# Side-by-side high and low weights in the router and the down product of a mixture-of-experts block

### What is the reference?

```python
probs = softmax(x @ router_w)
gates, idx = top_k(probs, 2);  gates = gates / sum(gates)
g = silu(einsum('bsd,edh->bseh', x, w_gate));  u = einsum('bsd,edh->bseh', x, w_up)
routed = einsum('bse,bsed->bsd', dense_g, einsum('bseh,ehd->bsed', g * u, w_down))
shared = silu(x @ ws_gate) * (x @ ws_up) @ ws_down
alpha = sigmoid(x @ sg_w + sg_b)
h = h + alpha * shared + (1 - alpha) * routed
```

### What was edited?

Seven things change. The router multiplies each of its three blocks of rows once, by 64 columns that hold the high and the low weights (32 each), and VectorE adds the halves as it reads the logits. The down product does the same with 384 columns, except for one block that needs the high half alone; ScalarE copies the second half, VectorE adds the first. The gate is multiplied into the hidden values and no longer into the result. TensorE's and VectorE's rounds are written out without loops, the experts are looked up in mid-round, and the next rows are transposed after the first up product. The rows in `routed` lie by token block, so that four rows of a partition are one piece of memory, and the output goes in 7 transfers where it went in 16. The zeros are written to `sorted_x` after the first weights.

```diff
@@ banks, transfers
-        def down_bank(j, last=False):
-            return bank[6 if last else 4][:, 0:D] if j == 2 else bank[7][:, j * D:(j + 1) * D]
+        def down_bank(j):
+            return bank[(7, 0, 1)[j]][:, 0:2 * D].rearrange("p (w d) -> p w d", w=2)
...
-                    row = 1 + (k * GROUPS + g) * GN
+                    rows = routed[1 + k * TILES * P:1 + (k + 1) * TILES * P, :].rearrange("(p t) d -> p t d", t=TILES)
                     sp.dma_start(back[k][:, g * GT:(g + 1) * GT, :],
-                                 routed[row:row + GN, :].rearrange("(t p) d -> p t d", p=P)).then_inc(s_back[g][k], 16)
-            for t in range(TILES):
...
+                                 rows[:, g * GT:(g + 1) * GT, :]).then_inc(s_back[g][k], 16)
+            parts = [(g * GT, g * GT + GT) for g in range(GROUPS - 1)] + [(t, t + 1) for t in range(TILES - GT, TILES)]
+            for a, b in parts:
...
@@ ScalarE
-                act.activation(lgT[:, g % 2, :], bank[6][0:ROUTER, :], ACT.Copy).then_inc(s_lgc, 1)
+                act.activation(lgT[:, g % 2, :], bank[6][0:2 * ROUTER, :], ACT.Copy).then_inc(s_lgc, 1)
...
+            def second_part(i, odd):
+                act.wait_ge(s_dest, i + 1)
                 for j in range(LANES):
-                    act.wait_ge(s_dn, LANES * i + (2, 2, 3)[j])
-                    act.activation(ys[:, odd, j, :], down_bank(j, last), ACT.Copy,
-                                   scale=slot_gate[:, odd, j:j + 1]).then_inc(s_ys, 1)
+                    act.wait_ge(s_dn, LANES * i + j + 1)
+                    act.activation(ys[:, odd, j, :], down_bank(j)[:, 1, :], ACT.Copy).then_inc(s_y2, 1)
@@ VectorE
-                dve.tensor_copy(lg[:, g * GT:(g + 1) * GT, :],
-                                bank[7][:, 0:GT * ROUTER].rearrange("p (t c) -> p t c", t=GT)[:, :, 0:EXPERTS + 1]
-                                ).then_inc(s_lgv, 1)
+                dve.tensor_reduce(lg[:, g * GT:(g + 1) * GT, :],
+                                  bank[7][:, 0:2 * GT * ROUTER].rearrange("p (t a c) -> p t c a", t=GT,
+                                                                          a=2)[:, :, 0:EXPERTS + 1, :],
+                                  AX.X, ALU.add).then_inc(s_lgv, 1)
...
+            def weighed_hidden(i, odd, j):
+                dve.wait_ge(s_si, LANES * i + j + 1)
+                dve.scalar_tensor_tensor(out=hs[:, j, :], in0=bank[2 + j][:, HID:2 * HID],
+                                         scalar=kept[:, odd, j, 1:2], in1=sgs[:, j, :], op0=ALU.mult,
+                                         op1=ALU.mult).then_inc(s_hs, 1)
...
+            def results(i, odd):
+                for j in range(LANES):
+                    dve.wait_ge(s_y2, LANES * i + j + 1)
+                    dve.tensor_tensor(ys[:, odd, j, :], down_bank(j)[:, 0, :], ys[:, odd, j, :],
+                                      ALU.add).then_inc(s_ys, 1)
+            def round_(i, more, odd):
+                dve.wait_ge(s_kept, i + 1)
+                weighed_hidden(i, odd, 0)
+                if i:
+                    places(i - 1, 1 - odd)
+                if more:
+                    low_rows(i + 1, 1 - odd)
+                weighed_hidden(i, odd, 1)
+                weighed_hidden(i, odd, 2)
+                if i:
+                    results(i - 1, 1 - odd)
...
-            with dve.Fori(1, ROUNDS // 2) as n:
...
+            for i in range(ROUNDS):
+                round_(i, i < ROUNDS - 1, i % 2)
@@ TensorE
-                for k, (x, w) in enumerate(pieces(x3t, wr, slice(0, ROUTER), slice(g * GN, (g + 1) * GN))):
-                    mm = pe.matmul(bank[6][0:ROUTER, :], w, x, start=k == 0, stop=k == 4)
+                for k, (a, b) in enumerate(((0, 0), (1, 0), (2, 2))):
+                    mm = pe.matmul(bank[6][0:2 * ROUTER, :], wr[:, b:b + 2, :].rearrange("p a r -> p (a r)"),
+                                   x3t[:, a, g * GN:(g + 1) * GN], start=k == 0, stop=k == 2)
...
+                if i >= 3:
+                    pe.wait_ge(s_ys, LANES * (i - 2))
...
-                    for n, (x, w) in enumerate(pieces(hsT, wdn, bass.ds(es[j] * D, D), slice(j * P, (j + 1) * P))):
-                        mm = pe.matmul(down_bank(j, not more), x, w, start=n == 0, stop=n == 4)
-                    mm.then_inc(s_dn, 1)
+                    elif more:
+                        pe.wait_ge(s_xlo, 2 * i + 4 + j)
+                    tok, cols, both = slice(j * P, (j + 1) * P), bass.ds(es[j] * D, D), down_bank(j)
+                    pe.matmul(both, hsT[:, 0, tok], wdn[:, 0:2, cols], start=True, stop=False)
+                    pe.matmul(both[:, 0, :], hsT[:, 1, tok], wdn[:, 0, cols], start=False, stop=False)
+                    pe.matmul(both, hsT[:, 2, tok], wdn[:, 2:4, cols], start=False, stop=True).then_inc(s_dn, 1)
+            def round_(i, more, odd, pair):
+                up(i, 0, experts[i][0], 1 - odd)
                 if more:
                     rows(i + 1, odd, pair)
-                up(i, 2, es[2], 1 - odd)
...
+                up(i, 1, experts[i][1], 1 - odd)
+                if more and i + 1 not in experts:
+                    look_up(i + 1, min(2, ROUNDS - 1 - i))
+                up(i, 2, experts[i][2], 1 - odd)
...
-            with pe.Fori(0, (ROUNDS - 3) // 4) as n:
...
+            for i in range(1, ROUNDS):
+                round_(i, i < ROUNDS - 1, (i + 1) % 2, (i + 1) // 2)
```

More of the change, by code:

```diff
@@ L98, in tower @@
         half_gb = sb("half_gb", [P, 1])
+        first_no = sb("first_no", [P, 1])
         lg = sb("lg", [P, TILES, EXPERTS + 1])
@@ L170, in tower @@
         pad = sb("pad", [P, 2, LANES])
-        slot_gate = sb("slot_gate", [P, 2, LANES])
         dest = sb("dest", [P, 2, LANES], I32)
@@ L178, in tower @@
         ys = sb("ys", [P, 2, LANES, D])
-        lgT = ys[0:ROUTER, :, :, :].rearrange("p a b c -> p (a b c)")[:, 0:2 * GN].rearrange("p (a n) -> p a n", a=2)
+        lgT = ys[0:2 * ROUTER, :, :, :].rearrange("p a b c -> p (a b c)")[:, 0:2 * GN].rearrange("p (a n) -> p a n", a=2)
         at_slot = xs[0:1, :, :, :].rearrange("p a b c -> p (a b c)")[:, 0:SLOTS * EXPERTS].rearrange(
@@ L254, in tower @@
         s_scat = [[sem(f"s_scat{k}{half}") for half in range(2)] for k in range(2)]
+        s_first = sem("s_first")
         s_no = sem("s_no")
@@ L274, in tower @@
         s_dn = sem("s_dn")
+        s_y2 = sem("s_y2")
         s_ys = sem("s_ys")
@@ L339, in _ @@
             sp.dma_start(ids[:, 0, :], windows[:, 2 * GN:3 * GN]).then_inc(s_win, 16)
-            sp.wait_ge(s_const, 1)
-            sp.dma_start(sorted_x.rearrange("(s p) d -> p s d", p=P),
-                         zero[:, :].unsqueeze(1).to_broadcast([P, SLOTS, ROW])).then_inc(s_zx, 16)
             sp.wait_ge(s_wlo, 2)
@@ L353, in _ @@
                     sp.dma_start(stage[:, j, :, :], w_gu[:, LANES * g + j, :, :]).then_inc(s_wst[j], 16)
+                if g == 0:
+                    sp.wait_ge(s_const, 1)
+                    sp.dma_start(sorted_x.rearrange("(s p) d -> p s d", p=P),
+                                 zero[:, :].unsqueeze(1).to_broadcast([P, SLOTS, ROW])).then_inc(s_zx, 16)
             sp.wait_ge(s_pv, 8 * GROUPS)
@@ L385, in _ @@
                 for k in range(2):
-                    row = 1 + (k * GROUPS + g) * GN
+                    rows = routed[1 + k * TILES * P:1 + (k + 1) * TILES * P, :].rearrange("(p t) d -> p t d", t=TILES)
                     sp.dma_start(back[k][:, g * GT:(g + 1) * GT, :],
-                                 routed[row:row + GN, :].rearrange("(t p) d -> p t d", p=P)).then_inc(s_back[g][k], 16)
-            for t in range(TILES):
[L390 to L393, removed]
+                                 rows[:, g * GT:(g + 1) * GT, :]).then_inc(s_back[g][k], 16)
+            parts = [(g * GT, g * GT + GT) for g in range(GROUPS - 1)] + [(t, t + 1) for t in range(TILES - GT, TILES)]
+            for a, b in parts:
+                sp.wait_ge(s_sum, 2 * ((b - 1) // GT) + 2)
+                sp.wait_ge(s_shr, b)
+                sp.dma_start(out[:, a * D:b * D].rearrange("p (t d) -> p t d", d=D), h[:, a:b, :]).then_inc(s_out, 16)
+            sp.wait_ge(s_out, 16 * len(parts))
         @block.gpsimd
@@ L473, in store @@
             def store(i, odd):
-                wait_apart(pool, s_dest, 2 * i + 2)
+                wait_apart(pool, s_dest, i + 1)
                 for j in range(LANES):
@@ L633, in gate @@
                 act.activation(sgs[:, j, :], bank[2 + j][:, 0:HID], ACT.Silu).then_inc(s_si, 1)
-            def results(i, odd, last=False):
-                act.wait_ge(s_dest, 2 * i + 2)
+            def second_part(i, odd):
+                act.wait_ge(s_dest, i + 1)
                 for j in range(LANES):
-                    act.wait_ge(s_dn, LANES * i + (2, 2, 3)[j])
-                    act.activation(ys[:, odd, j, :], down_bank(j, last), ACT.Copy,
-                                   scale=slot_gate[:, odd, j:j + 1]).then_inc(s_ys, 1)
```

(86 more changed lines are left out.)

### Where does the old version spend its time?

How to read it: one execution, slowest core, us unless ns; L and a number is a source line. 1 busy time by engine, 2 the same in 40 slices (tenths; PEclk the granted TensorE clock), 3 DMA queues, 4 the chain that set the end, 5 groups by cost and what they waited for, 6 DMA issues and landing times.

```text
span 297.6 us, 5508 instructions
## 1 busy us (share of the span) xinstructions
PE 272.3 (91%) x1700; PEld 243.2 (82%) x1701; DVE 181.7 (61%) x535; ACT 142.4 (48%) x321; POOL 121.2 (41%) x136
## 2 busy tenths in 40 slices
PE   1659999999999989999999998989989999999991
PEld 1648888988988967679989887979989999998890
DVE  2899797586387797487174221457565666553365
ACT  3338849647658642564031021336657575653200
POOL 0420673463462741002777773003554345546000
PEclk9999999999999999999999999999999999999998
DMA  5999223023023051000241223213433343111694
GB/s 145 326 260 193 92 55 107 0 58 104 1 64 97 2 170 68 3 1 9 74 133 67 80 81 95 66 42 88 110 99 93 93 109 106 53 55 63 192 307 155
DMA packets 25165, 29.14 MB, mean 98 GB/s; under 512 B 3176, under 2 KB 21179, under 8 KB 25143
## 3 DMA queue, kind: packets, MB, share of 16 engines
q1 hardware_dynamic: 21624, 21.76, 27.1%
q0 software_dynamic: 3408, 7.02, 6.9%
q10 hardware_dynamic: 110, 0.08, 0.1%
HBM read 16.38 MB, written 12.46 MB: 97 GB/s over the span
## 4 chain that ended last, share of the span: by engine, by line
PE 58%; DVE 11%; issue 9%; POOL 9%; DMA 6%; SPq 3%; ACT 2%; POOLq 1%; DVEq 0%; ACTq 0%
PE bank L1353 12%; POOL sorted_x L469 8%; PE bank L1371 7%; PE bank L1158 6%; PE bank L1165 5%; PE bank L1133 4%; PE bank L1117 4%; PE bank L1175 4%; DMA wgu<-routed 3%; PE bank L1131 2%; SPq L387 2%; PE bank L1220 2%; PE bank L1341 1%; PE bank L1343 1%; PE bank L1361 1%
## 5 line engine op out<-in xcount | busy, mean ns | idle before, releaser
L478 POOL DMA_INDIRECT routed<-ys,dest x39 | 38.0, 975 | 56.2 <-ACT ys L640 27.1
L1220 PE MATMUL bank<-x3t,wgu 128*128 128x512 f32 x240 | 58.8, 399 | 0.0
L1220 PEld LDWEIGHTS bank<-x3t,wgu 128*128 128x128 f32 x240 | 44.5, 188 | 10.5
L469 POOL DMA_INDIRECT sorted_x<-x,pos x32 | 32.6, 1019 | 29.7 <-DVE pos L960 20.2
L594 ACT ACTIVATE sg<-bank 128x512 f32<-128x512 f32 x24 | 14.4, 598 | 50.1 <-PE bank L1220 50.1
L781 DVE TENSOR_TENSOR hid<-bank,sg 128x512 f32<-128x512 f32 x24 | 16.6, 690 | 32.1 <-ACT sg L594 24.1
L1237 PE MATMUL bank<-wsdn,hid 128*128 128x192 f32 x192 | 32.3, 326 | 0.0
L1237 PEld LDWEIGHTS bank<-wsdn,hid 128*128 128x128 f32 x192 | 31.5, 190 | 0.5
L405 POOL TENSOR_TENSOR rstd<-var_eps,half_neg 128x4 f32<-128x4 f32 x12 | 12.8, 1068 | 43.4 <-DVE var_eps L687 43.4
L1029 DVE TENSOR_TENSOR hs<-bank,sgs 128x192 f32<-128x192 f32 x39 | 14.0, 358 | 21.7 <-ACT sgs L633 21.1
L418 POOL TENSOR_TENSOR wgu<-stage,wgu 128x768 fp32r<-128x768 f32 x12 | 21.9, 1853 | 9.7 <-DVE xt L716 9.5
(11 more groups left out here) (154 smaller groups left out, 516.7 us busy)
## 6 DMA issues: line engine op xcount, KB each, us to landing
stage<-w_gu_dram SPq DMA_DIRECT2D x12, 384.0 KB, 3.4
sorted_x<-zero SPq DMA_DIRECT2D x1, 3783.0 KB, 21.1
xs<-sorted_x SPq DMA_DIRECT2D x39, 97.0 KB, 2.0
wgu<-routed SPq DMA_DIRECT2D x8, 384.0 KB, 8.0
stage<-w_dn_dram SPq DMA_DIRECT2D x4, 384.0 KB, 4.5
out_dram<-h SPq DMA_DIRECT2D x16, 96.0 KB, 2.1
ids<-windows_dram SPq DMA_DIRECT2D x4, 198.0 KB
routed<-ys,dest POOLq DMA_INDIRECT x39, 2.3
```

What stands on the lines that cost most here:

```text
L469: pool.indirect_dma_start(out=sorted_x, out_offset=bass.IndirectOffsetOnAxis(ap=pos[:, k, t:t + 1].bitcast(U32), axis=0), in_=x3[:, t, :], ...
L478: pool.indirect_dma_start(out=routed, out_offset=bass.IndirectOffsetOnAxis(ap=dest[:, odd, j:j + 1].bitcast(U32), axis=0), in_=ys[:, odd, ...
L1220: mm = pe.matmul(bank[2 + 2 * (m % 2) + k][:, :], w, x, start=n == 0, stop=n == 4)
```

### What were the times without the change?

| what | value |
|---|---|
| time, median of 3 (lowest to highest) | 297.45 us (297.33 to 301.32) |
| the profiled execution's own time, span | 299.37 us, 297.6 us |
| TensorE products busy | 272.3 us (91%) |
| VectorE busy | 181.7 us (61%) |
| ScalarE busy | 142.4 us (48%) |
| GpSimd busy | 121.2 us (41%) |
| mean granted TensorE clock | 0.996 |
| chain of waits: PE, DVE, issue, POOL, DMA | 58%, 11%, 9%, 9%, 6% |

### What was expected?

The prediction took one chain from router to scatter, then TensorE pacing 13 expert rounds, then a tail, as the bound. Terms of 1.3 + 4.2 + 2.7 + 3.3 = 11.5 us off 297.45 gave 286.0 us, range 280.5 to 292.0.

### Did it help?

New time over old: 0.9635, so faster.

The changed kernel takes 286.21 us, median of 10 (284.43 to 288.34), against 297.49 us, median of 10 (295.14 to 302.06), for the kernel before. The ratio is 0.9635 with a 95% interval of 0.9592 to 0.9678: faster by 3.65%. Four of the ten runs of the kernel before, at 301.28 to 302.06 us, are in a slower state and stand outside the ratio; the other six have a median of 297.17 us, 11.0 us above 286.21. The profiled executions took 285.56 us (span 283.7) after and 299.37 us (span 297.6) before; they lie 13.8 us apart, so what the two traces show of start and tail is more than the change gives on the median.

What follows compares the result with a forecast made beforehand.

Steps and rivals of the forecast that it cites:

- the prediction's two terms for it: 13 expert rounds on TensorE: 4.2 us from fewer down products and 2.7 us from stalls recovered.
- The down product: Expert rounds: three products a lane (0.46 us) replace five (0.57 us), 0.32 us a round, 4.2 us over 13.
- The look-ups of experts: Expert rounds: TensorE's stops at look-ups and loop jumps; unrolled, with fewer words read in mid-round, 2.7 us back.
- the share recovered: Expert rounds: 2.7 us expected back from TensorE's stops at expert look-ups and loop jumps.
- The router: Before the scatter: three products fewer a group, 0.47 us less in each, minus about 0.1 us for VectorE's reduction: 1.3 us.
- three of the groups stand on the chain: Router: three of four groups, each 0.47 us shorter, count on the chain to the scatter, within the 1.3 us.
- The tail: After the rounds: gathering four rows as one piece, with the first tiles' adds out of the way, saves 3.3 us.
- the reason given: Tail: gathering four rows of a token block as one piece puts the transfer before TensorE, within the 3.3 us.
- The other half of the step: Tail: TensorE then ends the kernel, and the final sum of 0.96 us leaves the end.
- The rival: Expert rounds: VectorE falls behind, TensorE waits for low rows, rounds of about 6.8 us make 303.5 us; slower given 0.04.

### Why the prediction came out, and which of its steps did not

**The main cause is that TensorE's work in the 13 expert rounds became shorter.** This stage went from 85.16 to 75.77 us, 9.39 of the 11.0 us between the medians; the prediction's two terms for it were 4.2 and 2.7 us, 6.9 together. TensorE paces it before and after: in 11 rounds it was busy 63.66 of 65.69 us before and 58.75 of 58.75 us after. Two things were taken out of its stream.

- **The down product**, five products of 192 columns made three of 384, 192 and 384. The forecast was 0.32 us a round, 4.2 us in all. The two traces show just this for the group itself, 1.71 us before and 1.39 after. But putting five back alone, with everything else changed, gave 0.27 us a round: 3.57 us in the stage, and a time of 288.31 against 286.21 us. The term was right in kind and 0.6 us too large, as 15 narrow products took 1.66 us there, not the 1.71 us of the kernel before. The columns streamed are the same, 960 for each slot; a 192-column product came every 0.111 us, a 384-column one every 0.173 (2.60 / 15). By the formula of the Trainium skill, "TensorE: Matmul & The Clock Gate", section "LDWEIGHTS (loading the stationary operand)", an estimate for loading 128 columns of weights is 128 / 1.2 = 107 ns. The 0.111 us agrees with it, so a narrow product that is paced by its weight load fits, though no run changed the load alone.
- **The look-ups of experts**, which read the numbers of the experts from on-chip memory into TensorE's registers. The forecast counted 4.7 us of stops at look-ups and loop jumps and expected 2.7 back. The rounds after show no stop. Of what came back, the place of the look-up made 2.20 us (at the head of a round, where TensorE has nothing queued, the stage took 77.97 us) and reading 8 words and not 12 another 1.63 (79.60 us with 12 at the head). So the step that failed here is the share recovered, which was too low: these two alone are 3.83 us.
- 1.99 us of the 9.39 are left (9.39 - 3.57 - 3.83), for which the prediction had no term of its own. The kernel with 12 words at the head and no loops shows where they lie: 0.37 us before the first up product, some 1.4 us in rounds that end in a look-up, and the rest in the others. The largest piece, 0.60 us, is the round where the loop of the kernel before jumped back: it lasted 6.73 us, against 5.86 without loops and 0.27 for the down product. That speaks for the jump, but the loops that were written out and the rows that are transposed one product earlier were neither tried alone, so the cause stays open.

**The router** was forecast at 1.3 us: 0.47 us less in each of three groups that stand on the chain of waits, less 0.1. A group's product went from 1.27 to 0.85 us, 0.42 less, but all of it together gave 0.57 us (22.94 us from VectorE's last weighed rows of the attention to its choice of experts with the router's five products put back, 22.37 with three), and the median does not show it: 285.19 us with five. The failing step is "three of the groups stand on the chain". The chain before does run through three router products, but a second chain ends right beside it: the last group's residual, statistics, GpSimd's reciprocal root and the normed rows. A line of the chain before, the third group's five products:

```profile
117.91 1.18 PE bank L1194 x5
```

After the change this second chain decides: the chain of waits goes through the reciprocal root and the normed rows (1.26 us from 117.71), and of the router's products only the last group's are on it. TensorE waits for the normed rows ahead of the last group's transposes, where the timeline before showed no idle time of its matmuls. The line from the timeline after:

```profile
119.02 0.66 PE L1207 MATMUL bank<-ident,x 128*128 128x128 f32 x4 [0.96 <-DVE x L763]
```

With the router's five products put back these transposes began 16.80 us after the weighing, with three 16.82: what the earlier products saved went into that wait, and only the last group's saving reached the choice.

**The tail** was forecast at 3.3 us, by gathering in 3 KB pieces. The pair of profiled executions shows 2.18 us (26.31 to 24.13), but a second trace of the kernel before took 23.99 us, and five traces of kernels that gather 3 KB pieces took 23.08 to 24.61. With 768 B pieces put back the tail took 23.48 us. So the reason given is not borne out, and the gain is somewhere from nothing to 3 us, varying with the landing of transfers. The new order of the last adds and the fewer output transfers were not tried alone. The other half of the step held: TensorE now ends the tail (280.21 us, against sums that end at 279.15). Some of it is lost again: the sums stand earlier in VectorE's order, ahead of hidden values that TensorE needs, and TensorE waited 0.77 us for those.

**The start** had no term in the sum, and 1.7 us there are gained in the pair of traces (the choice came 2.28 us earlier, the router's 0.57 off). It is no fixed saving: two events can take it away. In the first trace of the kernel before, VectorE's first four normed rows took 3.22 us while GpSimd's subtraction of weights ran beside them. The same happened with look-ups of 12 words at the head of rounds; in the six other traces the rows took 1.40 us. In the second trace of the kernel before the wait for expert weights, queued behind the zeros for `sorted_x`, cost about as much instead. With the zeros put back early in the changed kernel neither happened (286.12 us), so moving the store takes away one way of being late, and is not shown to move the median.

**The rival** named as the strongest way to a slower kernel, VectorE falling behind with its added sums, TensorE waiting for low rows and rounds of 6.8 us, did not come: VectorE's busy time in 11 rounds rose from 39.08 to 49.96 us, TensorE did not wait for it there, and a round took 5.34 us.

So 286.0 us met 286.21 because errors cancelled, which is luck. The rounds gave 9.39 us where 6.9 were forecast, 2.5 more. The router gave 0.7 us less. Start and tail together gave about 1.0 us on the median (11.0 - 9.39 - 0.57), where 3.3 were forecast of the tail alone.

### What carries over to other kernels?

Where one activation block is multiplied by two blocks of weights, put the weights side by side and stream them in one product: the columns stay the same, but there are fewer products (three for five here, which gave 0.27 us a round and 3.57 us in all). Read registers where the engine has work queued, and read few: the same look-ups cost 2.20 us at the head of a round and nothing that shows between two products. A term of a chain counts only as far as no other chain ends beside it: three router products, each 0.42 us shorter, gave 0.57 us.

### What did the runs show of the hardware that was not expected?

- Gathering the same 3.1 MB in pieces of 768 B or of 3 KB took 12.0 and 12.4 us from the first issue to the last sum, though the queue needed 5.93 us to issue the first and 4.10 the second. The two traces of the kernel before, with 768 B too, took 15.5 and 13.1 us, so the size of the pieces does not stand out from the spread.
- Four operations of VectorE with two operands in SBUF took 1.40 us alone and 3.22 us beside a GpSimd subtraction. The timeline of the kernel that looks up 12 words at the head of rounds, with the collision, and then the one after the change, without it:

```profile
11.24 3.22 DVE L703 SCALAR_TENSOR_TENSOR h<-emb,rstd,bet 128x192 f32<-128x192 f32 x4
11.59 2.32 POOL L455 TENSOR_TENSOR wvg<-stage,wvg 128x896 fp32r<-128x896 f32 x1 [1.58 <-ACT wvg L576]
```

```profile
11.15 1.40 DVE L703 SCALAR_TENSOR_TENSOR h<-emb,rstd,bet 128x192 f32<-128x192 f32 x4
...
12.84 2.09 POOL L455 TENSOR_TENSOR wvg<-stage,wvg 128x896 fp32r<-128x896 f32 x1 [2.92 <-ACT wvg L576]
```

  The Trainium skill, "GPSIMD Engine Reference", section "1. Specifications", says that GpSimd's SBUF interfaces are shared with VectorE, with contention for VectorE's operations with two SBUF inputs; these rows agree. In the two traces with the collision the attention products started at 21.60 and 22.08 us, in the six others at 20.04 to 20.59. What sets which of the two comes first was not tried.
- Three 384 KB loads issued behind a 3.8 MB store by the same engine landed 9.8 to 12.4 us after their issue in the first trace of the kernel before, 10.3 to 12.2 in the second and 9.4 to 10.4 in the changed kernel with the store put back early. Issued ahead of the store, after the change, they took 4.9 to 6.7 us. It cost time only in the second trace, where ScalarE waited 2.5 us for them.
